# Local attention: the lower bound on the sums of squares moves from VectorE's stream to GpSimd's

**Profile.** How to read it: one execution, slowest core, us unless ns; L and a number is a source line. 1 busy time by engine, 2 the same in 40 slices (tenths; PEclk the granted TensorE clock), 3 DMA queues, 4 the chain that set the end, 5 groups by cost and what they waited for, 6 DMA issues and landing times. The chain is left out here.

```text
span 1672.0 us, 52181 instructions
## 1 busy us (share of the span) xinstructions
PE 1424.8 (85%) x21046; PEld 771.9 (46%) x21056; DVE 1266.0 (76%) x3491; ACT 990.1 (59%) x2152; POOL 541.3 (32%) x618
## 2 busy tenths in 40 slices
PE   4886999998668999999999788777888678999975
PEld 3631344333433555555555556555556442333333
DVE  5636688884988787788778589947699567898848
ACT  2330666665956666666667378833788423777764
POOL 0205565630010000000000379705799113334200
PEclk9885899999778999999999999979899785999997
DMA  5123434310110000000000000010200003222100
GB/s 160 30 38 98 120 80 95 78 40 8 46 40 2 2 9 9 9 3 9 30 3 3 9 3 0 1 50 1 51 1 0 16 12 85 43 54 39 32 2 26
DMA packets 61582, 55.94 MB, mean 33 GB/s; under 512 B 9866, under 2 KB 53054, under 8 KB 61382
## 3 DMA queue, kind: packets, MB, share of 16 engines
q1 hardware_dynamic: 60518, 52.74, 13.2%
q10 hardware_dynamic: 864, 0.39, 0.1%
HBM read 29.91 MB, written 1.05 MB: 19 GB/s over the span
## 5 line engine op out<-in xcount | busy, mean ns | idle before, releaser
L1968 ACT ACTIVATE probs_l2x<-probs_l2x,nmax_l2x 128x512 f32<-128x512 f32 x256 | 182.7, 715 | 154.8 <-DVE nmax_l2x L1838 154.7
L1838 DVE CUSTOM_DVE_ANT_0 probs_l2x<-s_ps_l2x,mask_b_l2x 128x512 f32<-128x512 f32 x248 | 161.1, 687 | 86.9 <-PE s_ps_l2x L2047 85.3
L1089 DVE CUSTOM_DVE_ANT_0 junk_l1x<-s_ps_l1x,mask_b_l1x 128x512 bf16<-128x512 f32 x256 | 166.2, 686 | 43.1 <-PE s_ps_l1x L1294 41.2
L1092 DVE TENSOR_REDUCE nmax_l3x<-s_ps_l3x 128x1 f32<-128x512 f32 x256 | 163.7, 683 | 32.4 <-PE s_ps_l3x L1294 30.6
L1151 ACT ACTIVATE pT_l1x<-st_ps_l1x 128x1024 f32<-128x1024 f32 x128 | 131.2, 1025 | 70.4 <-PE st_ps_l1x L1279 70.4
L1850 DVE STREAM_TRANSPOSE pT_l2x<-probs_l2x 128x512 f32<-128x512 f32 x256 | 166.4, 688 | 0.0
L2047 PE MATMUL s_ps_l2x<-kT_l2x_first,q_l2x 64*32 64x512 f32 x1984 | 137.7, 612 | 11.0 <-DVE nmax_l2x L1838 10.1
L2602 POOL TENSOR_TENSOR v_l2x_first<-kT_l2x_first,tb_l2a_first 128x256 f32<-128x256 f32 x112 | 117.5, 1076 | 32.0 <-ACT kT_l2x_first L2748 32.0
L2063 PE MATMUL pv_ps_l2x<-pT_l2x,v_l2x_first 32*64 32x256 f32 x4096 | 124.0, 383 | 3.5 <-issue 3.5
L2063 PEld LDWEIGHTS pv_ps_l2x<-pT_l2x,v_l2x_first 32*64 32x64 f32 x4096 | 91.3, 133 | 39.1 <-issue 14.7
L1781 POOL TENSOR_TENSOR spread_l2x<-inv_l2x,consts 128x512 f32<-128x512 f32 x16 | 17.6, 1102 | 266.7 <-DVE inv_l2x L1857 266.7
(11 more groups left out here) (517 smaller groups left out, 3435.5 us busy)
## 6 DMA issues: line engine op xcount, KB each, us to landing
mask_i_l1x<-in_mask SPq DMA_DIRECT2D x8, 512.0 KB, 4.8
maskT_i_l1x<-in_mask_t SPq DMA_DIRECT2D x8, 512.0 KB, 5.1
kT_l1x_first<-parts_l1x_first SPq DMA_DIRECT2D x60, 64.0 KB
kT_l3x_first<-parts_l3x_first SPq DMA_DIRECT2D x60, 64.0 KB
q_l1x<-parts_l1x_first SPq DMA_DIRECT2D x90, 32.0 KB
q_l3x<-parts_l3x_first SPq DMA_DIRECT2D x90, 32.0 KB
ctxT_l0x<-in_ctxT SPq DMA_DIRECT2D x9, 256.0 KB, 3.2
rows_l0x<-in_ctx SPq DMA_DIRECT2D x9, 256.0 KB, 4.2
```

Of the source, the lines that this page charges most:

```text
L1089: dve.tensor_tensor_reduce(out=junk[w][:], in0=s_ps[w][:], in1=mask_b[b % 2][:, j, :], scale=-1.0, scalar=3e38, op0=ALU.add, op1=ALU.min, ...
L1092: dve.tensor_reduce(to, s_ps[w][:], AX.X, ALU.max, negate=True).then_inc(m.s_drained[w].sem, 1)
L1838: dve.tensor_tensor_reduce(out=probs[n % 4][:], in0=score_bank(b, s, w), in1=mask_b[b % 2][:], scale=-1.0, scalar=3e38, op0=ALU.add, op1=A ...
L1968: act.activation(probs[n % 4][:], probs[n % 4][:], ACT.Exp, bias=nmax[:, b % 2, n:n + 1], scale=-1.0, accum_out=sums[:, r, w, qb:qb + 1]). ...
```

**Timings so far.**

| what | value |
|---|---|
| median of 3 runs | 1674.05 us (1671.0 to 1675.9) |
| the profiled execution: its own time, its span | 1673.81 us, 1672.0 us |
| busy over the span: PE, VectorE (DVE), ScalarE (ACT), GpSimd (POOL) | 85%, 76%, 59%, 32% |
| busy in the stretch 1200 to 1250 us (steady part of the second layer's local attention): PE, DVE, ACT, POOL | 43.28, 47.80, 44.06, 46.02 us |
| busy in the stretch 1250 to 1300 us | 40.82, 48.55, 43.63, 45.60 us |
| GpSimd products of `other_half` (L2602) and `own_part` (L2624), all 112 of each: shortest, median, longest | 712, 734, 1733 ns and 715, 731, 1715 ns |
| another small GpSimd operation of 128x16 float32 (L651, a tensor_tensor of another stage), mean | 223 ns |

**Reference program.**

```python
DIM, DEPTH, HEADS, DIM_HEAD, WINDOW = 128, 2, 8, 64, 64
B, N = 2, 1024

def l2norm(t):
    return t / jnp.clip(jnp.linalg.norm(t, axis=-1, keepdims=True), 1e-12)

def rotary_xpos(q, k):
    ...
    q = q * cos * scale + rotate_half(q) * sin * scale
    k = k * cos / scale + rotate_half(k) * sin / scale
    return (q, k)

def _layer(x, wqkv, qs, ksc, wo, lg, lb, w1, b1, w2, b2):
    b, n, _ = x.shape
    h = shift_token(x)
    qkv = h @ wqkv
    q, k, v = jnp.split(qkv, 3, axis=-1)
    ...
    q = l2norm(q) * qs
    k = l2norm(k) * ksc
    q, k = rotary_xpos(q, k)
    o = local_attention(q, k, v)
    o = o.transpose(0, 2, 1, 3).reshape(b, n, INNER)
    x = x + o @ wo
    ...
```

**Change tried.** VectorE no longer applies the bound; it only sums the squares. GpSimd applies it in a new function `clamp`, at two places of its stream: for tile 0 of chunk b right behind that tile's own-part products, and for tile 1 of chunk b at the beginning of `rotate(b + 1)`, that is behind tile 1's own-part products and ahead of the next chunk's. Each `clamp` waits for VectorE's sum of that tile. ScalarE's waits are the same semaphore as before (`squares_ready`), which GpSimd now raises.

```diff
@@ GpSimd @@
+                def clamp(b, j):
+
+                    pool.wait_ge(*m.step.after(CHAIN * b + 2 * j + 1))
+                    pool.sem_inc(m.passed.sem, 1)
+                    pool.tensor_scalar(ssc[:, j * 2 * NH:(j + 1) * 2 * NH], ss[:, j, :], 1e-24, None, ALU.max).then_inc(m.squares_ready.sem, 1)
+
                 def rotate(b, at):
 
+                    if not (isinstance(b, int) and b == 1):
+                        clamp(b - 1, 1)
                     for j in range(TPB):
                         if not (isinstance(b, int) and b == 1):
                             pool.wait_ge(*m.step.after(CHAIN * (b - 1) + 2 * j + 2))
@@
                             pool.wait_ge(*ring.empty(*at(QK + 2 * j + w)))
                             other_half(pool, j, w)
                         own_part(b, j, at)
+                        if j == 0:
+                            clamp(b, 0)
 
                 rotate(1, lambda f: prepared(1, f))
 
                 with pool.Fori(0, PAIRS - 1) as i:
                     for u in range(2):
                         rotate(2 * i + u + 2, lambda f: turn(i, u, f))
+                clamp(B - 1, 1)
@@ VectorE, in sum_squares @@
                     dve.tensor_reduce(ss[:, j, :], sq[j].rearrange("p (h e) -> p h e", e=HD), AX.X, ALU.add)\
                         .then_inc(m.step.sem, 1)
-                    dve.wait_ge(*m.step.after(CHAIN * b + 2 * j + 1))
-
-                    dve.tensor_scalar(ssc[:, j * 2 * NH:(j + 1) * 2 * NH], ss[:, j, :], 1e-24, None, ALU.max).then_inc(m.squares_ready.sem, 1)
-
```

**Forecast.** VectorE sets the pace before; after, a loop through GpSimd and ScalarE of 18.2 to 19.4 us a step against 17.0. 12 x 1.3 = 15.6 us, less about 2 for VectorE's relief, gave 1688 us, range 1674 to 1702.

**Effect.** The edit cost 1.2% of the run time.

With both bounds on GpSimd the kernel takes 1692.57 us (median of 6, 1687.26 to 1698.86) against 1672.99 us before: a ratio of 1.0121, 95% interval 1.0105 to 1.0138, so 19.6 us slower. The profiled execution took 1691.34 us, its span is 1689.4 us.

The account below looks back on a forecast made before the run.

Parts of the forecast that it names:

- VectorE sets the pace, and its relief is at most 9 us: Steady local attention steps: VectorE is busy 48 of every 50 us; moving 28 bounds relieves it of at most 9 us.
- Tile 1's bound comes 1.4 to 3 us late for ScalarE: Tile 1's bound stands behind GpSimd's own-part products, so ScalarE's logarithm starts about 3 us later, 1.4 in the step before.
- For tile 0 little changes: GpSimd comes to tile 0's bound when VectorE's sum is ready, so little changes there; no size given.
- GpSimd's own loop is 18.2 to 19.4 us; take 1.3 us a step, 12 times: Loop through GpSimd and ScalarE: 18.2 to 19.4 us a step against 17.0; 12 x 1.3 = 15.6 us lost.
- the 13.8 us from GpSimd's restart to the end of its products: Loop term on GpSimd in attention: restart to end of products takes 13.8 us, 15.0 in the step before.
- The strongest case for the other side: ScalarE's lateness stays within 0.8 to 1.4 us, GpSimd catches up, VectorE's relief shows: 1669 us; faster by over 0.3% 0.09.

Follow-up runs that it names:

- the two waits alone: Kernel before, plus ScalarE's tile 1 power waiting for that tile's rotation products and GpSimd, behind tile 0's own-part products, for VectorE's tile 0 sum: 1683.49 us, ratio 1.0067.

**Why the prediction was right, and where its mechanism was too small.**

The kernel took 1692.57 us instead of 1672.99, ratio 1.0121 (1.0105 to 1.0138). The prediction said 1688 us, in a range of 1674 to 1702, and slower with a chance of 0.77. Sign, range and cause in the large were right; one step left a side of the loop out.

**Main cause.** In the changed kernel two operations of GpSimd's strictly ordered stream close a circle through three engines. GpSimd bounds tile 1 only behind its eight rotation products, about 3 us after VectorE has the sum. ScalarE, in order, does the power, banks and exponentials late. VectorE waits about 2 us for the exponentials and sums tile 0 late. GpSimd waits 0.4 us for that sum before the bound of tile 0, and only then goes on to the eight products that stand ahead of the next tile 1 bound. Such a step takes 18.2 to 18.4 us, where ten steps before the change had a mean of 17.3. In four of ten steps TensorE's granted clock also falls to its lower level for 3 to 4 us, behind the wait for ScalarE; there GpSimd waits 1.0 to 1.3 us for the sum, and the step takes 19.0 to 19.2 us. The proof that place and not work is the cause: with the same 28 operations on GpSimd, but tile 1's bound one group of four products (3.5 us) earlier, the kernel took 1666.3 us (ratio 0.997, 0.995 to 0.9989), faster than before.

**Where the 19.6 us are.** With the two waits alone added to the kernel before, and no operation moved, the ratio was 1.0067 (1.0046 to 1.0088), 11 us. With three further bounds at each place a step at like clock grew by 1.1 us, 0.18 for each operation; the change itself has two such operations in a step, so 0.35 us times the 12 affected steps is 4 us (an estimate). That leaves some 4 to 5 us. The falls of the clock are worth, by an estimate from the steps of the changed kernel, four times 0.8 us and 1.6 us in a fifth step, some 5 us; but the kernel with the two waits had two such steps too, so part of this is in its 11 us already. This share was read from the traces, and no run isolates it.

**"VectorE sets the pace, and its relief is at most 9 us": not contradicted, and not tested by itself.** With only tile 0's bound moved the kernel took 1665.34 us (ratio 0.9965, 0.9941 to 0.999), 7 us faster than before, with a step of 16.6 us. In that step GpSimd too works without a wait, so the gain is not shown to be VectorE's relief alone. In the full change none of it is seen, since VectorE waits there.

**"Tile 1's bound comes 1.4 to 3 us late for ScalarE": right.** After the change ScalarE's logarithm waits 2.59 and 3.16 us for it in two successive steps. The same wait put on ScalarE in the kernel before, without moving an operation, made it slower by itself (ratio 1.0032, 1.0013 to 1.0052).

**"For tile 0 little changes": wrong, and this is the step that failed.** It was judged in the order of the kernel before, where the sum of tile 0 is ready as the products end. Once tile 1's lateness has made VectorE late, that sum is late too, and GpSimd stands still for it: with tile 1's bound alone moved a step takes 17.7 us, with both at full clock 18.3, and the 0.6 us between them match the wait of 0.41 and the bound of 0.24 us. With tile 1's bound alone on GpSimd the kernel took 1680.68 us (ratio 1.0047), a loss of 8 us; with tile 0's alone it gained 7; with both it lost 19.6. The 12 us between the first and the last are the term that the prediction left out. The falls of TensorE's clock, on which it said nothing, belong to them as the traces read, though no run isolates them: with tile 1's bound alone two of ten steps ran at 0.91 or 0.90, with both four.

**"GpSimd's own loop is 18.2 to 19.4 us; take 1.3 us a step, 12 times": the size was right by two errors against each other.** The loop through GpSimd and ScalarE alone, with tile 1's bound moved, measured 17.7 us, below the sum. The term that was too large is the 13.8 us from GpSimd's restart to the end of its products: with that bound alone moved this took 12.3 to 13.2 us in nine of ten steps and 13.9 in one. All rotation products together took 217.4 us before, 199.6 with tile 1's bound alone moved and 207.1 after the change. That they are stretched less because VectorE waits, as the prediction argued, fits these sums but was not isolated. The loop through VectorE and the clock made up for it: the five full steps grew by 1.4 us each in the first layer and 1.7 in the second (86.65 to 93.57 and 86.24 to 94.56 us), which matches the 1.3 by luck.

The strongest case for the other side (ScalarE's lateness stays small, GpSimd catches up, the kernel gets faster) came true in the two variants in which ScalarE is not held back: with only tile 0's bound moved (1665.34 us) and with tile 1's bound ahead of the own-part products (1666.3 us).

The Trainium skill, Perfetto Trace Analysis, "Optimizing Scalar/DVE Operations", warns that moving work between GpSimd and VectorE may not help since they share an SBUF port. Here it did help where the order was kept, by 0.3%, so the sharing is not what made this change slow. The Trainium skill, GPSIMD Engine Reference, "8. Key points", names VectorE instructions with two SBUF inputs among those that GpSimd collides with. The trace agrees: GpSimd's products take 0.71 us at the shortest and 1.81 at the longest for the same shape, and the small bound takes 0.96 us where a two-input multiplication of VectorE runs beside it (1195.52 us) and 0.24 beside VectorE's transposes (1256.86 us).

**What to carry to other kernels.**

- When an operation moves to another engine, price its place in that engine's stream first: read when its input is ready, when the stream reaches it, and who is released by it. Here the same 28 operations of 0.24 us lost 19.6 us at one place and gained about 5 us with half of them one group of products earlier.
- Do not judge two moved operations one by one against the old timing. After the first delay, ask which other inputs come late, and look for a circle through all engines; its length, not an engine's busy time, is the step.
- A busy share that falls on every engine while the span grows, as here in the attention (from 1205 to 1295 us VectorE went from 86.59 to 77.06 us and GpSimd from 84.45 to 72.84), means that the loop is made of waits and handovers; find it by following one step from a wait back to the same wait.

**What the runs showed of the hardware.**

- A waiting chain can lower TensorE's clock as well, and that lengthens the chain again. In the changed kernel steps of 18.2 us at a granted clock of 1.00 stand beside steps of 19.0 us at 0.91 with the same number of matmuls (360); their PE busy time is 14.35 and 15.79 us. The 0.91 is the mean of some 3 to 4 us at 0.50 and the rest at 1.00; two of the projection's matmuls took 1.95 us there and 1.12 us at full clock. TensorE had stood still for ScalarE 2.4 to 2.9 us ahead of the falls, and 1.9 to 2.8 us in the steps without one, so the length of this wait alone does not tell them apart. The Trainium skill, TensorE: Matmul & The Clock Gate, "HAM oscillation — how this bites in real kernels", tells of such falls behind waits. What decides whether a step falls stays open.
- Small GpSimd operations pipeline well: the bound is recorded with 0.24 us, and the next operation starts 0.20 us after it. Each of six more in a step cost 0.18 us of it, compared at like clock.
